# One combined-matrix transform for v, q and k, its evacuation on ScalarE, and merged vector operations in the second layer

**Profiler page.** One profiled execution on the slowest core, in us unless ns is written; L12 is line 12 of the kernel. 1 busy time (PEld: TensorE's weight loads), 2 busy tenths in 40 slices (PEclk: granted clock), 3 DMA queues, 4 the chain that ended last, 5 costly groups with the idle time before them and its releaser, 6 DMA issues.

```text
span 27165.5 us, 392186 instructions
## 1 busy us (share of the span) xinstructions
PE 25201.5 (93%) x108858; PEld 15962.0 (59%) x108858; DVE 24012.8 (88%) x43712; ACT 18651.0 (69%) x32088; POOL 1396.3 (5%) x1028
## 2 busy tenths in 40 slices
PE   6799997999979999799997999979999799997999
PEld 2466644666446664566645666456664566645666
DVE  6799987999879998799987999879998799987999
ACT  3577766777667776677766777667776677766776
POOL 0100001000010001100011000110001100011000
PEclk9899998999989999899998999989999899998999
DMA  2222212222122221322213222132221322113221
GB/s 50 73 48 49 48 33 76 50 48 50 29 75 49 48 49 28 77 48 49 48 27 81 48 49 48 23 81 49 48 48 26 84 49 48 44 25 84 49 48 45
DMA packets 1187602, 1379.58 MB, mean 51 GB/s; under 512 B 52202, under 2 KB 1120342, under 8 KB 1120982
## 3 DMA queue, kind: packets, MB, share of 16 engines
q1 hardware_dynamic: 1187159, 1374.72, 21.4%
HBM read 1104.11 MB, written 270.34 MB: 51 GB/s over the span
## 4 chain that ended last, share of the span: by engine, by line
issue 84%; PE 10%; POOL 2%; SPq 1%; DMA 1%; ACT 1%; DVE 0%; POOLq 0%; ACTq 0%; DVEq 0%
PE psum L671 3%; POOL arena L967 2%; PE psum L688 1%; PE psum L672 1%; SPq L414 1%; PE psum L628 1%; PE psum L718 1%; PE psum L650 1%; PE psum L651 1%; PE psum L709 1%; DMA arena<-in_x 1%; SPq L423 1%; PE psum L676 1%; ACT arena L817 0%; POOL arena L976 0%
## 5 line engine op out<-in xcount | busy, mean ns | idle before, releaser
L671 PE MATMUL psum<-WA,arena 128*128 128x304 f32 x24576 | 7073.0, 424 | 239.8 <-ACT arena L850 239.8
L671 PEld LDWEIGHTS psum<-WA,arena 128*128 128x128 f32 x24576 | 4594.2, 190 | 2113.6 <-issue 628.8
L1156 DVE SCALAR_TENSOR_TENSOR arena<-arena,tap_w 128x512 f32<-128x512 f32 x4096 | 3094.9, 756 | 145.4
L850 ACT ACTIVATE arena<-arena,cols 64x2048 f32<-64x2048 f32 (+1 forms) x768 | 3072.5, 4002 | 158.3 <-DVE arena L1242 133.8
L885 ACT ACTIVATE arena<-arena 80x1216 f32<-80x1216 f32 x1024 | 1246.7, 1218 | 2232.9 <-DVE arena L1252 2232.5
L672 PE MATMUL psum<-WB,arena 128*128 128x304 f32 x8192 | 2766.1, 419 | 0.0
L899 ACT ACTIVATE arena<-arena 128x304 f32<-128x304 f32 x3072 | 1402.7, 457 | 1697.0 <-DVE arena L1333 1697.0
L1252 DVE SCALAR_TENSOR_TENSOR arena<-arena 80x1216 f32<-80x1216 f32 (+1 forms) x2048 | 2165.3, 1096 | 2.4 <-ACT arena L867 2.4
L688 PE MATMUL psum<-arena,FR 128*80 128x304 f32 x6144 | 2126.7, 427 | 16.3 <-ACT arena L860 15.1
L766 ACT ACTIVATE arena<-psum,cols 64x512 f32<-64x512 f32 (+1 forms) x3312 | 2078.2, 649 | 32.2
L650 PE MATMUL psum<-arena,GR 80*128 80x304 f32 x6144 | 2090.5, 422 | 0.0
(11 more groups left out here) (162 smaller groups left out, 42244.5 us busy)
## 6 DMA issues: line engine op xcount, KB each, us to landing
arena<-x_scratch SPq DMA_DIRECT2D x1016, 512.0 KB, 7.7
arena<-in_x SPq DMA_DIRECT2D x804, 512.0 KB, 6.4
x_scratch<-arena SPq DMA_DIRECT2D x256, 512.0 KB, 9.2
arena<-x_scratch SPq DMA_DIRECT2D x512, 256.0 KB, 3.9
out<-arena SPq DMA_DIRECT2D x512, 256.0 KB, 9.1
arena<-band_scratch SPq DMA_DIRECT2D x8, 1344.0 KB, 5.8
arena<-x_scratch SPq DMA_DIRECT2D x8, 448.0 KB, 4.7
band_scratch<-arena SPq DMA_DIRECT2D x1, 1344.0 KB, 4.8
```

The costliest lines, as they stand in the source:

```text
L671: mm(o, pixels(q, slice(0, 128), 0, dx), WA[:, dx, :], start=(dx == 0), stop=False)
L850: i = fn(ynorm[p0:p1, k, a, w0:w0 + W, :], xraw[p0:p1, a].rearrange("p r w -> p w r"), ACT.Identity, bias=shift[p0:p1], scale=cols[p0:p1, ...
L1156: i = v.scalar_tensor_tensor(o, rows, tap_w[:, k:k + 1], o, ALU.mult, ALU.add)
```

**Timings so far.**

- median of 3 runs: 27163.17 us (27160.27 to 27168.4)
- the profiled execution: 27167.3 us, span 27165.5 us
- TensorE matmul: 25201.5 us busy, 93% of the span
- VectorE: 24012.8 us, 88%
- ScalarE: 18651.0 us, 69%
- GpSimd: 1396.3 us, 5%

**Task.**

```python
P, E = 8, 76                                   # 8 x 8 patches, 76 channels
hidden = einsum('bchw,oc->bohw', gn(x), w_hidden)          # 64 -> 4 * 76 channels
q, k, v, v_value = split(depthwise_conv3x3(hidden, w_dw), 4, axis=1)
qf, kf = rfft2(patch(q)), rfft2(patch(k))      # 8 x 5 complex frequencies of each patch
vf = replace_denormals(rfft2(patch(v)) * fft_param)
qk = replace_denormals(qf * kf)
qf, kf = replace_denormals(qf), replace_denormals(kf)
qkp = angle(qf) - angle(kf)
out1 = irfft2(abs(vf) * exp(1j * qkp))
out2 = irfft2(abs(qk) * exp(1j * angle(vf)))
out3 = irfft2(abs(qk) * exp(1j * qkp))
# layer norm over the 76 channels of each, times v_value, concatenated
cat = concatenate([v_value * layernorm(o) for o in (out1, out2, out3)], axis=1)
return x + einsum('bchw,oc->bohw', cat, w_proj)
```

**Change tried.** The forward transform of each of v, q and k becomes one matmul with a 128-column matrix `FC`: 64 + 32 rows of real parts and 64 rows of imaginary parts, with the frequencies that have no imaginary part, and those whose value is the mirror image of another, left out of one half. ScalarE evacuates each in four pieces (real, imaginary, and 12 mirrored rows of either), v too, into tiles of 108 rows that hold all frequencies. The multiplication by `fft_param` then reads SBUF. The thresholds, the squares, the guard, the layer norm's sums, deviations, squares, gating and scaling are each one instruction over all spectra or all three outputs in place of two or three. Three small VectorE operations of the layer norm's reciprocal root become four on GpSimd. ScalarE's squares come after the evacuations, and VectorE's norms after the deviations; `v_times_param` moves ahead in VectorE's order. The setup loads `param`, `GR` and `GI` in 84 small transfers in place of four.

```diff
+NR = 108
+MIR, SRC = 96, 32
+NIM = 64
+ROWS = []
+for a_ in range(2):
+    ROWS += [(0 + 2 * a_, a_, 0, 4, 2, 0), (64 + 2 * a_, a_, 0, 4, 2, 4),
+             (4 + 14 * a_, a_, 0, 1, 8, 1), (12 + 14 * a_, a_, 0, 1, 6, 2),
+             (44 + 10 * a_, a_, 6, 1, 2, 2), (46 + 10 * a_, a_, 0, 1, 8, 3),
+             (SRC + 6 * a_, a_, 1, 1, 3, 0), (SRC + 3 + 6 * a_, a_, 1, 1, 3, 4)]
+    ROWS += [(MIR + 6 * a_ + 3 * h_ + i_, a_, 7 - i_, 1, 1, 4 * h_) for h_ in range(2) for i_ in range(3)]
...
-        FR = sb("FR", [128, NF2])
-        FI = sb("FI", [128, NF2])
-        GR = sb("GR", [NF2, 128])
-        GI = sb("GI", [NF2, 128])
+        FC = sb("FC", [128, 128])
+        GR = sb("GR", [NR, 128])
+        GI = sb("GI", [NR, 128])
...
-        dft_bank = (2, 3, 0, 1, 2, 3)
+        dft_bank = (1, 2, 3)
...
                 def idft(n, t):
                     pe.wait_ge(outs_done, b * NSB + n + 1)
+                    if t >= 1:
+                        pe.wait_ge(dev_done, b * NSB + n)
                     for j in range(3):
-                        if t >= 1:
-                            pe.wait_ge(dev_done, b * 3 * NSB + 3 * n + (j - 2))
                         o = psum[:, 5 + j, 0:SBN]
-                        z = cross[:, t % 4] if j == 2 else outs[:, t % 2, 2 * j:2 * j + 2]
+                        z = cross[:, t % 2] if j == 2 else outs[:, t % 2, 2 * j:2 * j + 2]
                         mm(o, GR[:, :], z[:, 0, :], start=True, stop=False)
                         mm(o, GI[:, :], z[:, 1, :], start=False, stop=True).then_inc(idft_done, 1)
...
-                        if t >= 1 and q < 2:
-                            pe.wait_ge(ft_done, b * EMPTIED + out_(n - 1, t - 1, 2 + q) + 1)
-                        if t >= 1 and q >= 2:
-                            pe.wait_ge(vft_done, b * 2 * NSB + 2 * n - 3 + q)
+                        if t >= 1 and q >= 1:
+                            pe.wait_ge(ft_done, b * EMPTIED + out_(n - 1, t - 1, min(q - 1, 1)) + 1)
...
                 def dft(n, t):
                     pe.wait_ge(hdw_done, b * 4 * NSB + 4 * n + 4)
-                    for k in range(6):
-                        if k in (2, 3) and t >= 3:
-                            pe.wait_ge(ft_done, b * EMPTIED + tout(n, t, k - 1) + 1)
-                        if k >= 4:
-                            pe.wait_ge(ft_done, b * EMPTIED + out_(n, t, k - 4) + 1)
-                        mm(psum[0:NF2, dft_bank[k], 0:SBN], (FR, FI)[k % 2][:, :],
-                           hdw[:, t % 4, :, (k // 2) * E:(k // 2) * E + E],
+                    for k, part in enumerate((2, 0, 1)):
+                        if k == 0 and t >= 3:
+                            pe.wait_ge(ft_done, b * EMPTIED + tout(n, t, 2) + 1)
+                        mm(psum[:, dft_bank[k], 0:SBN], FC[:, :], hdw[:, t % 4, :, part * E:part * E + E],
                            start=True, stop=True).then_inc(dft_done, 1)
...
                 def thresholds(n, t):
-                    act.wait_ge(ft_done, b * EMPTIED + out_(n, t, 3) + 1)
+                    act.wait_ge(ft_done, b * EMPTIED + out_(n, t, 1) + 1)
                     if t >= 1:
                         act.wait_ge(n2_done, b * NSB + n)
-                    fn(over[:, 0:4, :], spec[:, t % 2], ACT.Relu, bias=edge_col[0:NF2],
-                       scale=STEEP).then_inc(over_qk, 1)
-                    act.wait_ge(vft_done, b * 2 * NSB + 2 * n + 2)
-                    fn(over[:, 4:6, :], vspec[:, t % 4], ACT.Relu, bias=edge_col[0:NF2],
-                       scale=STEEP).then_inc(over_v, 1)
+                    act.wait_ge(vft_done, b * NSB + n + 1)
+                    fn(over[:, :, :], spectra_vqk[:, t % 2], ACT.Relu, bias=edge_col[0:NR],
+                       scale=STEEP).then_inc(over_done, 1)
...
                 def rstds(n, t):
-                    act.wait_ge(var_done, b * 2 * NSB + 2 * n + 2)
+                    act.wait_ge(veps_done, b * NSB + n + 1)
                     if t >= 1:
-                        act.wait_ge(lr_dve, b * 2 * NSB + 2 * n)
-                    fn(lnst[:, 2, :], lnst[:, 1, :], ACT.Ln).then_inc(lr_act, 1)
+                        act.wait_ge(lr_pool, b * 3 * NSB + 3 * n)
+                    fn(lnst[:, 2, :], lnst[:, 1, :], ACT.Ln, scale=-2.0).then_inc(lr_act, 1)
...
                 def spectrum_squares(n, t):
-                    act.wait_ge(guard_qk, b * NSB + n + 1)
-                    fn(squares[:, 0:4, :], spec[:, t % 2], ACT.Square)
-                    act.wait_ge(guard_v, b * NSB + n + 1)
-                    fn(squares[:, 4:6, :], vspec[:, t % 4], ACT.Square).then_inc(sq_done, 1)
+                    act.wait_ge(guard_done, b * NSB + n + 1)
+                    fn(squares[:, :, :], spectra_vqk[:, t % 2], ACT.Square).then_inc(sq_done, 1)
...
                 def deviation_squares(n, t):
-                    for j in range(3):
-                        act.wait_ge(dev_done, b * 3 * NSB + 3 * n + (j + 1))
-                        if t >= 1 and j == 0:
-                            act.wait_ge(var_done, b * 2 * NSB + 2 * n - 1)
-                        fn(devsq[:, j], dev[:, t % 2, j], ACT.Square).then_inc(dsq_done, 1)
+                    act.wait_ge(dev_done, b * NSB + n + 1)
+                    if t >= 1:
+                        act.wait_ge(var_done, b * NSB + n)
+                    fn(devsq[:, :], dev[:, t % 2], ACT.Square).then_inc(dsq_done, 1)
                 def logs(n, t):
                     act.wait_ge(qk2_done, b * NSB + n + 1)
-                    fn(lnn[:, :, :], n2[:, t % 2, 2:4], ACT.Ln).then_inc(ln_done, 1)
+                    fn(lnn[:, :, :], n2[:, t % 2, 0:4:3], ACT.Ln).then_inc(ln_done, 1)
...
-                def spectrum(n, t):
+                def parts(n, t, z, re, im):
+                    fn(re[0:MIR], z[0:MIR], ACT.Copy)
+                    fn(im[0:NIM], z[NIM:128], ACT.Copy, scale=has_im[NIM:128])
+                    fn(re[MIR:NR], z[SRC:SRC + NR - MIR], ACT.Copy)
+                    fn(im[MIR:NR], z[NIM + SRC:NIM + SRC + NR - MIR], ACT.Copy, scale=-1.0).then_inc(ft_done, 1)
+                def spectrum_v(n, t):
+                    if t >= 1:
+                        act.wait_ge(vft_done, b * NSB + n)
+                    act.wait_ge(dft_done, b * USES + use(n, t, 0) + 1)
+                    parts(n, t, psum[:, dft_bank[0], 0:SBN], vraw[:, 0, :], vraw[:, 1, :])
+                def spectrum_qk(n, t):
                     if t >= 2:
                         act.wait_ge(prod_done, b * NSB + n - 1)
-                    for c in range(4):
-                        act.wait_ge(dft_done, b * USES + use(n, t, c) + 1)
-                        fn(spec[:, t % 2, c, :], psum[0:NF2, dft_bank[c], 0:SBN], ACT.Copy).then_inc(ft_done, 1)
+                    act.wait_ge(dft_done, b * USES + use(n, t, 2) + 1)
+                    z = spec[:, t % 2].rearrange("p (c a) n -> p a c n", a=2)
+                    parts(n, t, psum[:, dft_bank[1]:dft_bank[2] + 1, 0:SBN], z[:, 0], z[:, 1])
                 def layer1(m, s, g):
                     new, old = 1 <= s < NSB + 1, 2 <= s < NSB + 2
@@ -936,19 +968,21 @@
                         normalise_rows(row + 1, (s // SBROW + 1) % 2, s % SBROW - 1)
                     if old:
                         copy_vv(m - 2, s - 2)
-                    if new:
-                        spectrum_squares(m - 1, s - 1)
                     if s < NSB:
                         for q in range(BLK):
                             evacuate(m, s, q)
                     if s >= 3:
                         transposed(m, s)
                     if new:
-                        logs(m - 1, s - 1)
+                        spectrum_squares(m - 1, s - 1)
+                    if s < NSB:
+                        spectrum_v(m, s)
                     if old:
                         deviation_squares(m - 2, s - 2)
+                    if new:
+                        logs(m - 1, s - 1)
                     if s < NSB:
-                        spectrum(m, s)
+                        spectrum_qk(m, s)
                     if new:
                         roots(m - 1, s - 1)
...
+                def variance_eps(n, t):
+                    if t >= 1:
+                        pool.wait_ge(lr_pool, b * 3 * NSB + 3 * n)
+                    pool.wait_ge(var_done, b * NSB + n + 1)
+                    pool.sem_inc(pool_go, 1)
+                    nc.gpsimd.tensor_scalar(lnst[:, 1, :], lnst[:, 0, :], -0.5 / E, -0.5e-5, ALU.mult,
+                                            ALU.add).then_inc(veps_done, 1)
+                def newton(n, t):
+                    if t >= 1:
+                        pool.wait_ge(cat_done, b * NSB + n)
+                    pool.wait_ge(lr_act, b * 3 * NSB + 3 * n + 3)
+                    pool.sem_inc(pool_go, 1)
+                    tt(lnst[:, 5, :], lnst[:, 4, :], lnst[:, 1, :], ALU.mult).then_inc(lr_pool, 1)
+                    pool.wait_ge(lr_pool, b * 3 * NSB + 3 * n + 1)
+                    pool.sem_inc(pool_go, 1)
```

(164 more changed lines are left out.)

22 lines of the change are left out of this document (11 added, 11 removed).

**Forecast.** ScalarE would set 18.7 us in three steps of four, TensorE 17.3 us in the fourth; 0.55 to 0.65 us saved over 8 x 128 steps, less some tens of us of setup, gives 26,560 us, range 25,850 to 27,150 us.

**After the run.** New time over old: 1.0068, so slower.

The changed kernel takes 27,346.67 us (median of 4 runs, 27,337.57 to 27,357.92), against 27,163.08 us before: a ratio of 1.0068, with a 95% interval of 1.005 to 1.0085. It is slower by 0.7%, where 26,560 us had been forecast.

The account below looks back on a forecast made before the run.

Parts of the forecast that it names:

- merged instructions: ScalarE in the second layer: merging the squares of the deviations and the thresholds gives back 0.9 us of fixed cost.
- The fourth step: Second-layer step in which ScalarE normalises no rows: TensorE was forecast to set it at 17.3 us.
- TensorE and VectorE get lighter: Second layer, each step: three fewer matmuls take 1.5 us off TensorE; VectorE loses about 1.5 us too.
- ScalarE sets the steps with rows: Three second-layer steps of four: ScalarE was forecast to set 18.7 us, with about 16.7 us busy and some 2 us waiting.
- the evacuation of the spectra: ScalarE's copies in the second layer: v about 1.34 us, q and k together 2.4 us or so.
- The waits: ScalarE's steps with rows: some 2 us together for the spectrum of v, the deviations and the norms.
- The feared chain over GpSimd: Second layer: deviations to GpSimd's small operations stretch ScalarE's or VectorE's step past 19 us, about 27,500 us; slower had 0.12.

**Why the prediction was wrong.**

**The main cause.** The change took three matmuls (1.5 us from start to start) and 1.4 us of vector work off each step and gave ScalarE 3.3 us of evacuations, of which its merged instructions gave back 0.6 to 0.8: its busy time in a step with rows rose from 15.05 to 17.55 to 17.80 us. In the three steps of four in which ScalarE also normalises rows (4.0 us), the loop through ScalarE became longer than the 18.85 us that TensorE had needed: 19.1 to 20.4 us. The fourth step fell to 17.3 us, but the average rose from 18.85 to 18.99 us; 27 us of setup and 69 us between the layers came on top. Leaving out the four 12-row pieces of a step, nothing else (the mirrored frequencies then keep a constant value), took the kernel from 27,347 to 26,150 us, 3.7% under the kernel before the change. That is the number that shows it.

**TensorE and VectorE get lighter: right, and in part lucky.** VectorE's busy time fell by 1,385 us, 1.35 us a step, with 1.5 forecast; TensorE's by 1,161 us, 1.1 us a step, with 1.5 forecast. The fourth step takes 17.33 us with 17.3 forecast as TensorE's load. But TensorE idles for 0.50 us of it, and the step fell to 17.05 us when the 12-row pieces were left out and to 17.09 us when the pieces overlapped again: TensorE's load is not all that sets it, and that the numbers agree is in part luck.

**ScalarE sets the steps with rows: right in kind, short in size.** The forecast had 18.7 us there, 16.7 us of work and 2 us of waits; the medians are 20.2, 19.1 and 19.35 us, with 17.55 to 17.80 us of work. This is the step that failed: at 18.7 us these three steps would have been a little shorter than before, at 19.1 to 20.2 us they eat up what the fourth gains. The term mis-sized is the evacuation of the spectra: 1.34 us for v and 2.4 us for q and k were forecast, 1.82 and 2.83 us were measured, 0.9 us more. (The merged instructions gave back 0.1 to 0.3 us less than the 0.9 forecast; the forecast's own terms add up to 15.05 + 2.4 - 0.9 = 16.55 us and not 16.7.) The forecast took it that pieces overlap as plain evacuations do, four of 304 columns in 1.34 us. These pieces are read from partitions 0, 64, 32 and 96 on, and each began only when the one before had ended: 0.43 us apart instead of 0.32. That is some 0.11 us for each of the six pieces that follow another; the scale that is read per partition adds 0.09 us to two of them (0.51 us against 0.42 for a piece of as many columns with a constant scale). With the pieces read from equal start partitions in pairs, they overlapped by 0.1 us again within each pair, and the kernel took 27,094 us, 253 us less. The trace of before held the warning in the first layer, where pieces of 64 partitions by 512 columns are read from partition 0 or 64 on, mostly in turn:

```profile
703.46 4.05 ACT L766 ACTIVATE arena<-psum,cols 64x512 f32<-64x512 f32 x6
```

Taken singly, they last 0.67 to 0.69 us each and start 0.68 to 0.70 us apart, but for the fifth: it reads and writes from partition 64 on, as the fourth does, and starts 0.59 us behind it. The Trainium skill (VectorE: DVE Perf Modes, "Two Vector instructions with no wait between them") gives a model for VectorE in which an instruction is held if its input or output starts in another group of 32 partitions than the last read or write of that memory did. ScalarE's gaps in this trace agree with it: also the first piece of q and k, which starts on partition 0, begins only 0.03 us after the instruction before it has ended, and the last read of PSUM before it had begun on partition 96.

**The waits: close in sum, wrong on which of them matter.** Some 2 us were forecast, for the spectrum of v, the deviations and the norms. ScalarE idles 1.5 to 1.6 us in the second and third step with rows: 0.8 us for the spectrum of v, 0.5 us for the norms, the rest in gaps of 0.01 to 0.1 us; none for the deviations. v's four pieces fill a time in which ScalarE would otherwise wait for the deviations: with two of them left out (0.85 us), the wait for the deviations became 0.82 us. Only the pieces of q and k lengthen the step. So of the 0.9 us by which the evacuations were mis-sized only the 0.43 us of q and k reached the step; the second step with rows is 0.4 us above the forecast's 18.7.

**The first step with rows: not forecast.** It takes 20.0 or 20.4 us, about 1 us more than the next, with ScalarE idle for 2.6 us in one of 20.36 us:

```profile
15036.71 1.37 ACT L884 ACTIVATE arena<-psum 128x304 f32<-128x304 f32 x4 [2.14 <-PE psum L703]
15042.78 0.42 ACT L938 ACTIVATE arena<-psum 96x304 f32<-96x304 f32 x1 [1.30 <-PE psum L713]
...
15037.63 1.53 PE L733 MATMUL psum<-consts,arena 128*128 128x128 f32 x12 [0.59 <-DVE arena L1428]
```

TensorE comes late out of the short step before: ScalarE waits 2.14 us for the end of the convolution, and the third part of that convolution had itself started only when the spectra of q and k had left their banks. TensorE's transposes then wait 0.59 us for VectorE's scaled deviations, and ScalarE waits 1.30 us for the transform of v, 0.5 us more than in the other steps. Returning the small operations from GpSimd to VectorE made it 0.18 us longer, not shorter (27,409 us in all). How its excess divides between TensorE and VectorE was not isolated. An estimate of what the forecast missed by 787 us, from the numbers above: 0.43 us x 1,024 = 440 us from the pieces of q and k (all four positions of a step shrank by 0.24 us when 0.27 us of them was taken back), 1 us x 256 = 260 us from this step, and 69 us between the layers, whose cause no run isolates.

**The feared chain over GpSimd: not the cause.** The forecast's way to be slower was a chain from the deviations over the norms and logarithms to GpSimd's four small operations. With these back on VectorE the other three positions of a step stayed the same to 0.01 us, so GpSimd's part of it costs nothing. That the merged vector operations hand over later than single ones did, which may be behind the 0.5 us of wait for the norms, no run took back by itself.

**The order: it protects the change.** With the squares ahead of the evacuations and the norms ahead of the deviations again, both at once, the kernel took 32,252 us. TensorE's idle time before the transposes grew to 3.5 us, and behind it the granted clock was 0.50 for nearly 6 us of its work, so that matmuls of 304 columns started 1.01 us apart instead of 0.51.

**What to carry to other kernels.**

When work moves from a full engine to one with idle time, add up the receiving engine's longest step, not its average: 69% busy over the span hid steps in which ScalarE was at 15 of 18.85 us. Count what is moved in instructions and their start-to-start distance: a 12-row piece costs as much as a 96-row one, and pieces that are read from changing start partitions did not overlap here. Work put in front of a hand-over costs its own time and whatever the other engine loses by idling, its clock included.

**What the runs showed of the hardware.**

ScalarE's overlap of successive instructions, about 0.1 us, is lost when the partition from which the pieces are read in PSUM changes: start-to-start 0.43 against 0.32 us at 304 columns, 0.69 against 0.57 us at 608 columns, with durations equal to 0.02 us and the same PSUM banks. The number of partitions does not matter: 12 x 304 takes 0.41 us, 96 x 304 takes 0.42 us.

TensorE's granted clock stayed at 1.00 (2.4 GHz) in the changed kernel's stretch from 15,000 to 16,000 us, with single idle times of up to 1.28 us, as it did in the kernel before, which had none there. It fell to 0.50 (1.2 GHz) in the kernel that made TensorE idle 3.50 us in every step. The Trainium skill (TensorE: Matmul & The Clock Gate, Part 1) describes the same two levels, half rate after idleness and full rate after sustained work; the trace agrees with 0.50 and 1.00 in the stretches shown.
